# Unused TensorE products, later copies of z and later turns of C where a state-space scan starts

### What is the reference?

```python
xr, z = jnp.split(x @ W_in.T, 2, axis=-1)
...
xs = jax.nn.silu(xc.transpose(0, 2, 1))            # xc: a causal convolution of xr
dt_r, b_sel, c_sel = jnp.split(xs @ W_x.T, [DT_RANK, DT_RANK + D_STATE], axis=-1)
dt = jax.nn.softplus(dt_r @ W_dt.T + b_dt)
a_diag = -jnp.exp(A_log)
def step(h, inp):
    dt_t, b_t, c_t, x_t = inp
    a_bar = jnp.exp(dt_t[:, :, None] * a_diag)
    h = a_bar * h + (dt_t * x_t)[:, :, None] * b_t[:, None, :]
    y = jnp.einsum('bds,bs->bd', h, c_t) + D * x_t
    return (h, y)
...
return y * jax.nn.silu(z) @ W_out.T
```

### What does the change do?

Three things change. `keep_busy(4)` puts four products of the bf16 identity with itself, 512 columns each, into PSUM bank 0, behind the turned tiles 1, 3 and 2 of round 0 and behind tile 0 of round 1; nothing reads them. ScalarE copies z's second half behind decay factors 2 to 5 instead of 0 to 3. For the second half, C is turned behind the fourth W_dt product instead of the first. TensorE also waits once, ahead of the turned tiles, until dt of the second half is there.

```diff
@@
-    AT_BENT = (29.0, 29.5, 30.0, 30.5)
+    BUSY_BANK, AT_BENT = 0, (29.0, 29.5, 30.0, 30.5)
@@ ScalarE, the loop over the rounds
                     a_ready.step(A(whole(A_BANKS[n % 2]), dt_t[:, d, half_cols(h)], ACT.Exp, scale=a_neg[:, s:s + 1]))
-                    if q == 0:
-                        keep_z(TH + d)
+                    if 2 <= n < 2 + TH:
+                        keep_z(TH + n - 2)
@@ TensorE, ahead of the scan
                     dt_psum[h].step(mm(whole(FRONT[h][d % 2]), w_dt[:, d * P:(d + 1) * P], x_rows[0:R, cols],
                                        start=True, stop=True))
-                    if d == 0:
+                    if d == (DTL - 1 if h else 0):
                         for i in range(TH):
@@ TensorE, the turned tiles
+            def keep_busy(times):
+
+                for _ in range(times):
+                    mm(PS[:, BUSY_BANK, :].rearrange("p (a n) -> p a n", a=4), identb[:, :],
+                       identb[:, :].unsqueeze(1).broadcast_to([P, 4, P]), start=True, stop=True)
+
@@
+            wait(dt_ready[1], DTL)
             parts = due([turns_of_scan(), steps_of_scan()])
             for q in range(ROUNDS):
                 wait(h_ready, (q + 1) * DTL)
@@
                     h_T.step(last)
+                    if (q, n) in ((0, 1), (0, 2), (0, 3), (1, 0)):
+                        keep_busy(4)
                     if q and n:
                         sum_states(q - 1, j)
```

### Where does the old version spend its time?

The page is one execution under the profiler, slowest core; times in us unless marked ns, Lnnn a source line. Parts: engine busy times, 40 slices in busy tenths (PEclk is TensorE's granted clock), DMA queues, the critical chain, the costliest instruction groups (busy, mean ns, idle before and its releaser), DMA issues. The chain is left out here.

```text
span 581.4 us, 9764 instructions; the slowest of 8 cores (577.2 to 581.4 us)
## 1 busy us (share of the span) xinstructions
PE 510.7 (88%) x3814; PEld 327.1 (56%) x3814; DVE 402.7 (69%) x655; ACT 318.4 (55%) x465; POOL 299.6 (52%) x245
## 2 busy tenths in 40 slices
PE   2999898999989999898998969888889788888997
PEld 2945865555555777565443445444546545447746
DVE  2436667999989612546847589999998999994101
ACT  1312112443434777764656668888876788865230
POOL 1000060999999301011124179999998999941100
PEclk9999779999999999999999979999999999999999
DMA  7964575500000000000010211111111111000011
GB/s 199 269 216 126 153 238 186 152 3 3 2 3 1 6 2 2 2 1 1 1 39 0 56 37 37 54 47 46 56 41 51 37 36 37 20 0 1 0 37 36
DMA packets 22195, 32.47 MB, mean 56 GB/s; under 512 B 4515, under 2 KB 13219, under 8 KB 22147
## 3 DMA queue, kind: packets, MB, share of 16 engines
q1 hardware_dynamic: 20918, 30.73, 18.2%
q10 hardware_dynamic: 1232, 1.12, 0.6%
HBM read 24.25 MB, written 1.21 MB: 44 GB/s over the span
## 5 line engine op out<-in xcount | busy, mean ns | idle before, releaser
L1019 ACT ACTIVATE arena<-PS 128x1024 f32<-128x1024 f32 x72 | 73.6, 1024 | 68.8 <-PE PS L1737 52.1
L833 POOL TENSOR_TENSOR arena<-arena 128x1024 f32<-128x1024 f32 x44 | 103.4, 2363 | 14.9 <-DVE arena L1429 14.5
L1301 DVE TENSOR_REDUCE slots<-PS 128x1 f32<-128x512 f32 (+3 forms) x152 | 93.0, 658 | 17.4 <-PE PS L1727 15.6
L2086 PEld LDWEIGHTS PS<-ident,arena 128*128 128x128 f32 x512 | 58.3, 143 | 79.2 <-DVE arena L1529 30.6
L2086 PE MATMUL PS<-ident,arena 128*128 128x128 f32 x512 | 74.2, 280 | 27.5 <-ACT z_first L1038 17.9
L1082 ACT ACTIVATE PS<-arena,a_neg 128x512 f32<-128x512 f32 x128 | 87.7, 688 | 13.1 <-DVE arena L1529 11.5
L1529 DVE TENSOR_TENSOR_SCAN arena<-PS,carry,arena 128x512 f32<-128x512 f32 x64 | 78.6, 1267 | 5.1 <-ACT PS L1082 4.9
L1529 DVE TENSOR_TENSOR_SCAN arena<-PS,arena 128x512 f32<-128x512 f32 x64 | 73.7, 1202 | 5.9 <-ACT PS L1082 5.8
L1724 PE MATMUL PS<-arena 96*128 96x512 bf16 (+3 forms) x192 | 58.4, 341 | 5.9 <-DVE slots L1301 2.0
L1737 PE MATMUL PS<-arena 99*128 99x128 bf16 x576 | 55.4, 219 | 0.0
L833 POOL TENSOR_TENSOR arena<-arena,cos 128x1024 f32<-128x1024 f32 x20 | 47.2, 2362 | 12.4 <-DVE arena L1529 12.4
(11 more groups left out here) (243 smaller groups left out, 918.7 us busy)
## 6 DMA issues: line engine op xcount, KB each, us to landing
arena<-b_d SPq DMA_DIRECT2D x22, 256.0 KB, 3.2
arena<-arena SPq DMA_DIRECT2D x22, 192.0 KB
cos<-b_d SPq DMA_DIRECT2D x10, 256.0 KB, 3.4
arena<-arena SPq DMA_DIRECT2D x22, 64.0 KB
z_first<-in_x SPq DMA_DIRECT2D x2, 512.0 KB, 8.7
arena<-in_WqT SPq DMA_DIRECT2D x1, 1024.0 KB, 12.2
arena<-in_WkT SPq DMA_DIRECT2D x1, 1024.0 KB, 15.4
w_in<-in_WvT SPq DMA_DIRECT2D x1, 1024.0 KB, 16.0
```

The source lines that it names most:

```text
L833: u_ready.step(pool.tensor_tensor(u_r[u % UPAIRS], dtx[:, 2 * p:2 * p + 2, half_cols(h)], bb[q % BRING].unsqueeze(1).broadcast_to([P, 2, H ...
L1019: ins = A(pT[g % P_RING], PS[:, 2 * (g % 2):2 * (g % 2) + 2, :].rearrange("p a n -> p (a n)"), ACT.Exp, scale=SCALE)
L1301: smax_read.step(V.tensor_reduce(slots[:, h * NT + q:(h + heads - 1) * NT + q + 1:NT, a // HALF:a // HALF + 1], parts, AX_X, ALU.max))
L2086: last = tr(PS[:, TURN_BANKS[j % 2], d * P:(d + 1) * P], h_r[q % HROUNDS][:, d, j * P:(j + 1) * P], ident[:, :])
```

### How fast was the old version?

| | |
|---|---|
| time, median of 3 runs | 588.89 us (588.75 to 589.3) |
| profiled execution: its time, its span | 583.39 us, 581.4 us |
| busy: PE, DVE, ACT, POOL | 510.7, 402.7, 318.4, 299.6 us |
| scans, first start to last start | 329.0 to 516.9 us, 128 of them, median 1196 ns (first half), 1272 ns (second half) |
| DVE's waits for decay factors, 326 to 352 us | 5.8 us in 5 waits |
| mean granted clock of the cores | 0.976 to 0.982 |

### What did the forecast say?

VectorE was taken to set the pace where the scans begin, waiting there for decay factors. Gains of 2.4 us (copies), 0.5 us (C's turns) and 2.2 us (clock) sum to 5.1 us: 583.8 us, range 582.0 to 587.4 us.

### What happened to the run time?

The edit saved 1.0% of the run time.

The changed kernel took 581.82 us (median of 4 runs, 580.09 to 584.73) against 589.1 us for the kernel before on the same chip; the ratio is 0.9895, 95% interval 0.9858 to 0.9932, a gain of 6.2 us (the two medians by themselves are 7.3 us apart). Compared once more later (13 runs against 17) the ratio was 0.9947, interval 0.9927 to 0.9968. A ratio leaves out the runs in which the cores of one die were longer at a lower clock than those of the other.

The account below looks back on a forecast made before the run.

Parts of the forecast that it names:

- C's turns: Ahead of the scans: turning C later clears the second W_dt product, for which Softplus waited 0.73 us; 0.5 us gained.
- The copies: Start of the scans: copying z two factors later cuts four waits, 2.96 us together, to 0.6 us; 2.4 us gained.
- The clock: Scan's 2.85 us wait: unused products in PE's idle time keep the clock up (three in four), gaining 2.2 us.
- The way to a slower kernel: Clock still falls, groups lie in late half-clock PE, 2.85 us wait grows 3 us and more: 590.2 us; slower 0.05.

### Why was the prediction right on the time and only in part on the terms?

The prediction gave 583.8 us, 5.1 us faster, from three terms: 2.4 us from the later copies of z, 0.5 us from C's later turns, 2.2 us from a clock kept up by the unused products. In the first comparison the kernel took 581.82 us, 0.2 us under the predicted range of 582.0 to 587.4 us; by its ratio, 0.9895 of 588.89 us, it is 582.7 us, inside. The traces show less: 3.7 us gained between the first W_dt product of the first half and the last scan's start. In them, scans wait for decay factors early (the second to the fifth) and once more 17 to 21 us behind the first scan, which is called the late wait here. The measurements, with the parts of the change left out in turn:

| kernel | first W_dt product to first scan, us | first to last scan, us (cores) | TensorE's clock behind the first turned tiles |
|---|---|---|---|
| before | 35.6 | 186.7 to 187.0 (7), 187.9 (1) | falls on 8 of 8 cores, for 6.8 us |
| unused products alone | 35.6 | 185.7 to 185.8 (8) | stays up |
| later copies of z alone | 35.6 | 182.7 (5), 184.0 (1), 185.6 (2) | stays up; falls 3.4 us; falls 6.8 us |
| all but the unused products | 35.0 | 182.6 (1), 184.1 to 184.4 (7) | stays up; falls 3.4 us |
| all, two products in a group | 35.0 | 183.1 to 183.2 (8) | stays up |
| the whole change | 35.0 | 183.6 to 183.7 (24, in three profiles) | stays up |

**The main cause is that the second to fifth scans no longer wait for decay factors that stand behind copies of z; a clock that no longer falls comes second.** The unused products, added to the kernel before, shorten the stretch of the scans by about 1.1 us on seven cores, to 185.7 to 185.8 us. With them in place, the later copies of z and C's later turns shorten it to 183.7 us, 2.1 us more; this is the work of the copies, as with the clock up it makes no more than 0.1 us whether C is turned early (182.7 us) or late (182.6 us). C's turns give 0.55 us ahead of the scans. That is 3.7 us. The shares hang on the order, as the parts act on each other: added last, to the later copies and turns, the unused products gain 0.4 to 0.7 us on the seven cores whose clock fell and lose 1.1 us on the one where it didn't.

**The copies: the mechanism and nearly the size were right.** The prediction said that four waits (1.49 us and three of 0.49 us, 2.96 us together) would shrink to 0.6 us, 2.4 us gained. In the kernel before, on core 7, the three stand before these scans:

```profile
333.44 1.22 DVE L1529 TENSOR_TENSOR_SCAN arena<-PS,arena 128x512 f32<-128x512 f32 x1 [0.49 <-ACT PS L1082]
...
335.15 1.22 DVE L1529 TENSOR_TENSOR_SCAN arena<-PS,arena 128x512 f32<-128x512 f32 x1 [0.49 <-ACT PS L1082]
...
336.87 2.34 DVE L1529 TENSOR_TENSOR_SCAN arena<-PS,arena 128x512 f32<-128x512 f32 x2 [0.49 <-ACT PS L1082]
```

Two waits were left in the changed kernel: 0.46 us before the sixth scan, and 0.27 us 10.6 us behind the first one, which every kernel with the later copies has and none without them. So 2.2 us of early waits went. The late wait grew by 0.2 us, from 0.73 us with the unused products alone to 0.90 us with all, which leaves the 2.1 us. With the later copies alone and the clock falling for 6.8 us, the late wait grew to 3.0 us, from 1.6 to 2.0 us on seven cores before, and that kernel gained only 1.2 us in the stretch.

**C's turns: right.** Softplus waited 0.17 us instead of 0.73 us, and from the first W_dt product to the first scan it was 0.55 us less.

**The clock: the mechanism was right, the size was the step that failed.** The prediction said that the unused products fit into TensorE's idle time, hold the clock, and take away 2.2 us of the late wait. They hold it: behind the first turned tiles it is 1.00 on 24 of 24 cores in three profiles of the changed kernel, where it fell on 8 of 8 before and on 7 of 8 with the groups alone left out. But the term is 1.1 us on seven cores, for two reasons. First, it was taken from the one core whose late wait was 2.85 us; on the seven others it was 1.6 to 2.0 us. The clock was low for 6.8 us on all eight, but on that core it fell about 2 us later behind the first scan (12.7 us, not 10.1 to 10.8 us). For a core like that the term was right: 187.9 less 185.8 us is 2.1 us. Second, the groups weren't free. The first three stand in or near TensorE's idle time. The fourth, behind tile 0 of round 1, does not: behind that tile TensorE has no idle time to spare. In the changed kernel, on core 2, it stands between two turned tiles of round 1 of which the second was ready too, as the round's scans were done at 339.93 us and its bank was free at 339.58 us:

```profile
341.03 0.63 PE L2093 MATMUL PS<-ident,arena 128*128 128x128 f32 x4
341.49 1.03 PE L1995 MATMUL PS<-identb 128*128 128x512 bf16 x4
342.35 0.60 PE L2093 MATMUL PS<-ident,arena 128*128 128x128 f32 x4
```

342.35 - 341.49 is 0.86 us of TensorE for one group. The Trainium skill, "TensorE: Matmul & The Clock Gate", section "Back-to-back issue gap", gives 512/2.4 + 2.5 ns from one such product by itself to the next at the upper level, an estimate of 0.86 us for four; the trace agrees. Without groups and with the clock up, the stretch took 182.6 us (one core) and 182.7 us (five cores, C turned where it was before), so the four groups of four products cost 1.0 to 1.1 us of it, and groups of two, with 183.1 us, cost 0.5 us. The starts point to the fourth group for nearly all of it: counted from the first scan, the first of these tiles starts at 11.37 us here and at 11.25 us on the core without groups whose clock stayed up, 0.12 us apart, and the second comes 0.86 us behind a group that only this kernel has. What is left if that group alone is dropped was not tried.

**The way to a slower kernel did not open.** It was that the clock falls all the same and the groups come on top, 590.2 us. Behind the first turned tiles the clock fell on no core that had the groups. What a fall costs was seen without them, beside cores that stayed up: 1.3 to 1.8 us for 3.4 us at the lower level, 2.9 us for 6.8 us.

**What the groups are worth in time.** The change without the groups gave a ratio of 0.9937 (0.9916 to 0.9958), the whole change on another chip 0.9947 (0.9927 to 0.9968): the time doesn't tell the two apart. By the traces the groups turn 182.6 to 185.6 us, as the clock may have it, into 183.6 to 183.7 us on all 24 cores. Where the clock would have stayed up they lose 1.0 to 1.1 us, where it would have fallen for 3.4 us they gain 0.3 to 0.7 us, for 6.8 us 1.9 us.

**What stays open.** The first comparison has a gain of 4.0 to 8.4 us by its interval, the second of 1.9 to 4.3 us; 3.7 us of 589 is a ratio of 0.9937, inside the second and just outside the first. Ahead of the W_dt products the two kernels have the same program, yet the first scan starts at 324.6 to 329.0 us before, 324.1 to 330.3 us after and 325.4 to 334.6 us in the second comparison, by core. That spread is larger than the difference to be explained, and the slowest core sets the time. Near the end of the scans the clock falls again on some cores, 6 of 8 before and 4, 5 or 8 of 8 after, which makes the rest of the span 66.0 us instead of 64.5 us. Whether chance there made the first comparison large, or something else did, was not shown. So it is partly luck that 5.1 us lies near the first comparison's 6.2 us: the terms, as the traces have them, come to 3.7 us.

### What carries over to other kernels?

Read a suspected term on all cores before it goes into the sum: here the slowest core, which a profile's page shows, had a late wait of 2.85 us where the others had 1.6 to 2.0 us. Work that only keeps TensorE busy stands in its queue like any other: count it against the first stretch behind it in which TensorE is full, and try half of it, which here held the clock too, on eight cores of one profile, and cost half. Where an in-order engine must serve both a pacemaker (the decay factors) and a side job (the copies), put the side job behind as many of the pacemaker's steps as its buffers allow.

### What did the runs show of the hardware?

TensorE's clock fell from its upper (2.4 GHz) to its lower level (1.2 GHz) although TensorE wasn't idle: in the kernel before, core 0, it fell between 336 and 338 us, behind 0.26 us of work in 334 to 336 us and 1.15 us in the 2 us ahead of that. And one program did both. With the later copies of z alone, core 4 fell for 6.8 us, from 336 to 338 us on, behind 1.09 us of work in 334 to 336 us, and core 0 stayed up through 1.08 and 0.32 us of work in two stretches of 2 us:

```profile
340.00:342.00 2.00, 1.08 (x8) 0.86 (x8) 2.00 (x3) 1.78 (x4) 2.00 (x1) 1.00 0.19 69
342.00:344.00 2.00, 0.32 (x4) 0.34 (x4) 1.73 (x2) 2.00 (x4) 1.53 (x3) 1.00 0.24 62
```

"TensorE: Matmul & The Clock Gate" in the Trainium skill, section "What's actually happening", calls the number of products that run slow run-variable, by the phase of the monitor at the start of the kernel. That fits cores that differ with one program; no run here shows the phase itself. The stretches at the lower level came in two lengths in these traces, 3.4 us and 6.8 us, added up from the granted clock of stretches of 1 us. Against cores that stayed up, with the same program or with C turned later, the shorter one cost VectorE 1.3 to 1.8 us and the longer one 2.9 us. Where a stretch lay counted too: in the kernel before, all eight cores had 6.8 us of it, and the late wait rose from 1.64 us to 1.95 us as the fall came 10.1 to 10.8 us behind the first scan, and to 2.85 us where it came 12.7 us behind it.
